# Grouped attention: the f16 parts of the probabilities turned by a transposing DMA, and two sets of score banks

## The reference, cut to the layer that changes

The model has four attention layers and four feed-forward layers on x (16 x 100 x 256) and a context (16 x 1444 x 256). The change is in the third attention (16 query heads of 128, 4 key/value heads).

## Time and profile before

| | before |
|---|---|
| time, median of 3 (range) | 658.17 us (657.17 to 658.25) |
| profiled execution: time, span | 657.64 us, 655.9 us |
| TensorE busy | 606.5 us (92%) |
| VectorE busy | 416.2 us (63%) |
| ScalarE busy | 347.7 us (53%) |
| GpSimd busy | 56.1 us (9%) |
| DMA packets, data | 17316, 40.03 MB |
| grouped attention's exponentials, first and last start | 318.1 us, 528.8 us |

### The profile page before, as it was taken

The page is one execution under the profiler, slowest core; times in us unless marked ns, Lnnn a source line. Parts: engine busy times, 40 slices in busy tenths (PEclk is TensorE's granted clock), DMA queues, the critical chain, the costliest instruction groups (busy, mean ns, idle before and its releaser), DMA issues.

```text
span 655.9 us, 12798 instructions; the slowest of 8 cores (649.5 to 655.9 us)
## 1 busy us (share of the span) xinstructions
PE 606.5 (92%) x5151; PEld 445.3 (68%) x5151; DVE 416.2 (63%) x999; ACT 347.7 (53%) x698; POOL 56.1 (9%) x77
## 2 busy tenths in 40 slices
PE   5699999999998999999899999998999998999995
PEld 3345555556996689755467777654677778998684
DVE  5675556552543555699778886897788864433425
ACT  2988887886312322477565554675655532223330
POOL 3000000000131012300000000000000001671000
PEclk9899999999998989999999999999999997999899
DMA  8920000000158604600000000000000000557300
GB/s 241 306 72 2 2 2 2 2 2 3 33 192 299 209 0 152 234 1 0 1 1 1 1 1 1 1 0 1 1 1 1 1 1 1 176 168 222 89 1 12
DMA packets 17316, 40.03 MB, mean 61 GB/s; under 512 B 1922, under 2 KB 12038, under 8 KB 17002
## 3 DMA queue, kind: packets, MB, share of 16 engines
q1 hardware_dynamic: 17258, 39.22, 18.6%
HBM read 39.01 MB, written 0.20 MB: 60 GB/s over the span
## 4 chain that ended last, share of the span: by engine, by line
PE 77%; ACT 11%; DVE 10%; issue 2%; DVEq 0%; ACTq 0%
PE psum L907 12%; PE psum L1682 8%; PE psum L570 7%; PE psum L554 6%; PE psum L1623 6%; PE psum L914 6%; PE psum L526 5%; ACT g_pr L1783 5%; PE psum L1706 4%; PE psum L1692 3%; PE psum L1282 2%; PE psum L1719 2%; PE psum L1642 2%; PE psum L1669 2%; PE psum L1303 2%
## 5 line engine op out<-in xcount | busy, mean ns | idle before, releaser
L907 PE MATMUL psum<-XT,W 128*128 128x200 f32 x448 | 89.1, 347 | 0.0
L645 ACT ACTIVATE a_pr<-psum 128x800 f32<-128x800 f32 (+1 forms) x96 | 80.1, 836 | 10.9 <-PE psum L554 4.3
L971 POOL TENSOR_TENSOR m_h<-m_hu,m_WB 128x200 f32<-128x200 f32 x56 | 37.0, 664 | 544.3 <-ACT m_WB L959 501.1
L907 PEld LDWEIGHTS psum<-XT,W 128*128 128x128 f32 x448 | 79.8, 199 | 0.1
L1794 ACT ACTIVATE g_pt<-psum 128x500 f16<-128x500 f32 (+1 forms) x96 | 44.4, 499 | 66.1 <-PE psum L1692 66.1
L1682 PE MATMUL psum<-g_KT,g_QT 128*100 128x512 f16 (+1 forms) x288 | 64.6, 369 | 12.3 <-ACT g_pr L1783 11.6
L1623 PE MATMUL psum<-g_Wkv,ctx_parts 128*128 128x512 f16 (+1 forms) x288 | 68.4, 379 | 0.0
L1886 DVE TENSOR_TENSOR g_pt<-psum,g_pt 128x500 f16<-128x500 f32 (+1 forms) x96 | 51.7, 568 | 17.1 <-ACT g_pt L1794 17.0
L1874 DVE TENSOR_REDUCE g_mx<-psum 100x1 f32<-100x512 f32 (+1 forms) x96 | 58.4, 654 | 5.4 <-PE psum L1682 4.6
L1682 PEld LDWEIGHTS psum<-g_KT,g_QT 128*100 128x100 f16 x288 | 33.9, 124 | 38.2 <-ACT g_pr L1783 16.9
L946 ACT ACTIVATE m_th<-psum 128x200 f32<-128x200 f32 x56 | 18.9, 337 | 74.0 <-PE psum L907 74.0
(11 more groups left out here) (276 smaller groups left out, 908.3 us busy)
## 6 DMA issues: line engine op xcount, KB each, us to landing
W<-in_L_W SPq DMA_DIRECT2D x28, 768.0 KB, 4.4
c_values<-in_ctx SPq DMA_DIRECT2D x4, 1280.0 KB
h_ctxT<-in_ctxT SPq DMA_DIRECT2D x2, 1444.0 KB, 12.4
g_Wq<-in_L_Wq SPq DMA_DIRECT2D x1, 2048.0 KB, 15.6
g_Wo<-in_L_Wo SPq DMA_DIRECT2D x1, 2048.0 KB, 23.5
c_values<-in_ctx SPq DMA_DIRECT2D x8, 82.0 KB
h_Wkv<-in_L_WkvT SPq DMA_DIRECT2D x1, 512.0 KB, 10.8
g_raw<-in_L_Wk SPq DMA_DIRECT2D x1, 512.0 KB, 5.8
```

What stands on the lines that cost most here:

```text
L645: nc.scalar.activation(pr[0:m, n % 2, r, :, :], k.psum[0:m, bank:bank + 2, 0:4 * S], ACT.Exp).then_inc(exp_done, 1)
L907: last = nc.tensor.matmul(k.psum[:, at + c % BUF, 0:T], weights.gate_up(first + c, n, w), k.XT[:, w, :], start=(w == 0), stop=(w == DC - 1))
```

```diff
-TAIL = 5
+LAG = 5
+TAIL = LAG + 3
+TROWS = 112
+HL = 3
+LOWER = 2 * BANK
+VSZ = [min(P, M - t * P) for t in range(MT)]
...
-    IN_STEP = {0: [7, 8], 1: [9], 2: [10, 11]}
+    IN_STEP = {0: [7], 1: [8], 2: [9], 3: [10], 4: [11]}
+    sc = lambda n: NS * (n % 2)
...
-    pr = sb("pr", [S, 2, M])
-    pt = sb("pt", [P, 2, 2, MT, 2, S], F16)
+    pr = [shared[0:S, 0:M], sb("pr", [S, M])[:]]
+    hl = [sb(f"hl{n}", [TROWS, 2, MT * P], F16) for n in range(HL)]
+    pt = [sb(f"pt{n}", [P, 2, 2 * MT, TROWS], F16) for n in range(2)]
...
+    def turned_in(eng, n):
+        eng.wait_ge(pt_in[n % 4], 16 * (n // 4 + 1))
+    def run_sp(sp):
+        for n in range(B * H2):
+            sp.wait_ge(ph_ready, n + 1)
+            sp.wait_ge(pl_pool, n + 1)
+            sp.wait_ge(pl_dve, n + 1)
+            wait(sp, o_done, n // 2 - 1)
+            sp.dma_start_transpose(pt[n // 2 % 2][:, n % 2, :, :], hl[n % HL][:].rearrange("p x m -> p (x m)")).then_inc(pt_in[n % 4], 16)
+    def run_pool(pool):
+        for n in range(HL):
+            nc.gpsimd.memset(hl[n][:].bitcast(F32), 0.0).then_inc(blank, 1)
+        for n in range(B * H2):
+            pool.wait_ge(ph_ready, n + 1)
+            nc.gpsimd.tensor_tensor(hl[n % HL][0:S, 1, 0:LOWER], pr[n % 2][:, 0:LOWER], hl[n % HL][0:S, 0, 0:LOWER],
+                                    ALU.subtract).then_inc(pl_pool, 1)
...
         def scores(h, b):
...
-            wait(pe, e_ready, b * H2 + h)
+            wait(pe, e_ready, b * H2 + h - 1)
...
-        def transpose(h, b):
...
-        def values(p, half, b):
+        def values(p, b):
+            wait(pe, ot_ready, b * PAIRS + p)
...
+            for n in range(2):
+                turned_in(pe, b * H2 + 2 * p + n)
             g = 2 * p // GRP
-            for t in range(half * MT // 2, (half + 1) * MT // 2):
+            for t in range(MT):
...
         def head_step(s, b):
             if s < H2:
                 scores(s, b)
-            if 1 <= s < H2 + 1:
-                transpose(s - 1, b)
             for t in IN_STEP.get(s, []):
                 project_values(t, b)
-            if 5 <= s < H2 + 5 and s % 2 == 1:
-                output((s - 5) // 2, b)
-            if 3 <= s < H2 + 3:
-                values((s - 3) // 2, (s - 3) % 2, b)
+            if s % 2 == 1 and 0 <= (s - LAG - 2) // 2 < PAIRS:
+                output((s - LAG - 2) // 2, b)
+            if s % 2 == 1 and 0 <= (s - LAG) // 2 < PAIRS:
+                values((s - LAG) // 2, b)
...
         def exps(h, b):
+            n = b * H2 + h
+            act.wait_ge(nb_ready, n + 1)
+            wait(act, pl_pool, n - 1)
+            wait(act, pl_dve, n - 1)
+            nc.scalar.activation(pr[n % 2], flat(n)[:, 0:M], ACT.Exp, ...
...
+        def probabilities_high(h, b):
+            n = b * H2 + h
+            act.wait_ge(e_ready, n + 1)
+            if n < HL:
+                act.wait_ge(blank, HL)
+            else:
+                turned_in(act, n - HL)
+            nc.scalar.activation(hl[n % HL][0:S, 0, 0:M], pr[n % 2], ACT.Copy).then_inc(ph_ready, 1)
...
-            for g in range(NS):
-                dve.wait_ge(s_done, (b * H2 + h) * NS + g + 1)
-                nc.vector.tensor_reduce(mx[:, h % 2, g:g + 1], k.psum[0:S, SC + g, 0:min(BANK, M - g * BANK)],
+            dve.wait_ge(s_done, n + 1)
+            nc.vector.tensor_reduce(top[:, n % 2:n % 2 + 1], flat(n)[:, 0:M], AX.X, ALU.max).then_inc(top_ready, 1)
...
+        def probabilities_low(h, b):
+            n = b * H2 + h
+            dve.wait_ge(ph_ready, n + 1)
+            nc.vector.tensor_tensor(hl[n % HL][0:S, 1, LOWER:M], pr[n % 2][:, LOWER:M], hl[n % HL][0:S, 0, LOWER:M],
+                                    ALU.subtract).then_inc(pl_dve, 1)
```

More of the change, by code:

```diff
@@ L50 @@
 VALUES = 4 * B * MT * D
-GROUPED = 51200
+GROUPED = 43008
 def equal_runs(sizes, start, end):
@@ L1464, with __init__ @@
     uses_bank = True
-    def __init__(self, k, room, *drams):
+    def __init__(self, k, room, raw_room, *drams):
         self.k, self.drams = k, drams
@@ L1470, in __init__ @@
         self.Wq, self.Wo = sb("Wq", [P, DC, H2 * HD2]), sb("Wo", [P, H2, D])
-        self.raw = sb("raw", [P, 2 * DC, KVW])
+        self.raw = raw_room.sb("g2_raw", [P, 2 * DC, KVW])
         self.Wkv = sb("Wkv", [P, 2, 2, DC, KVW], F16)
@@ L1566, in grouped_attention @@
     LT = 2
-    TB = 5
-    NB = -(-MT // TB)
     NS = -(-M // BANK)
-    SC, TR, OUT, Y = 0, 3, 6, 7
+    OUT, Y = 6, 7
     KB, TA, VB = 0, 3, 6
@@ L1575, in grouped_attention @@
     IN_SLOT = {5: [0], 8: [1], 11: [2], 14: [3], 15: [4], 16: [5], 17: [6]}
-    IN_STEP = {0: [7, 8], 1: [9], 2: [10, 11]}
+    IN_STEP = {0: [7], 1: [8], 2: [9], 3: [10], 4: [11]}
     rows = MSZ + [S] * QI
+    sc = lambda n: NS * (n % 2)
+    flat = lambda n: k.psum[0:S, sc(n):sc(n) + NS, :].rearrange("p g n -> p (g n)")
     sb = lambda name, shape, dt=F32: room.sb(f"g2_{name}", shape, dt)
@@ L1580, in grouped_attention @@
     ln = Layernorm(k, "ln2", room, LN_BANKS)
-    sq = sb("sq", [P, KVW])
+    shared = room.sb("g2_shared", [P, 3 * KVW])
+    sq, nn = shared[:, 0:KVW], shared[:, KVW:3 * KVW].rearrange("p (n d) -> p n d", n=2)
     ssq, lnn, rn = sb("ssq", [P, KV2]), sb("lnn", [P, KV2]), sb("rn", [P, KV2])
-    nn = sb("nn", [P, 2, KVW])
     KT = sb("KT", [P, 2, KV2, M], F16)
@@ L1586, in grouped_attention @@
     V = values_room.sb("g2_V", [P, 2, MT, KVW], F16)
-    pr = sb("pr", [S, 2, M])
-    pt = sb("pt", [P, 2, 2, MT, 2, S], F16)
+    pr = [shared[0:S, 0:M], sb("pr", [S, M])[:]]
+    hl = [sb(f"hl{n}", [TROWS, 2, MT * P], F16) for n in range(HL)]
+    pt = [sb(f"pt{n}", [P, 2, 2 * MT, TROWS], F16) for n in range(2)]
     ot = sb("ot", [P, 2, 2 * S])
-    mx, top, nb = sb("mx", [S, 2, NS]), sb("top", [S, 2]), sb("nb", [S, 2])
+    top, nb = sb("top", [S, 2]), sb("nb", [S, 2])
     total, rs = sb("total", [S, H2]), sb("rs", [S, H2])
@@ L1593, in grouped_attention @@
         sem(n) for n in ("a", "vp", "vh", "v", "sq", "ssq", "ln", "rn", "nn", "ta", "hi", "tar"))
-    s_done, mx_ready, top_ready, nb_ready, e_ready, rs_ready, t_done, ph_ready, pt_ready, o_done, ot_ready, y_done, x_step = (
-        sem(n) for n in ("s", "mx", "top", "nb", "e", "rs", "t", "ph", "pt", "o", "ot", "y", "xs"))
+    s_done, top_ready, nb_ready, e_ready, rs_ready, blank, ph_ready, pl_pool, pl_dve, o_done, ot_ready, y_done, x_step = (
+        sem(n) for n in ("s", "top", "nb", "e", "rs", "blank", "ph", "plp", "pld", "o", "ot", "y", "xs"))
+    pt_in = [sem(f"pt{n}") for n in range(4)]
     def turned_item(j):
@@ L1617, in batches, with products @@
             tail(s, B - 1)
+    def run_sp(sp):
[12 more added lines that the diff above has]
+                                    ALU.subtract).then_inc(pl_pool, 1)
     def run_pe(pe):
-        def products(out, m, t, kv, b):
+        def products(out, m, at, kv, b):
             for c in range(DC):
                 for j, (x, y) in enumerate(PARTS):
-                    last = nc.tensor.matmul(out, k.context.parts[:, b, x, c, MOFF[t]:MOFF[t] + m], gw.Wkv[:, kv, y, c, :],
+                    last = nc.tensor.matmul(out, k.context.parts[:, b, x, c, at:at + m], gw.Wkv[:, kv, y, c, :],
                                             start=(c == 0 and j == 0), stop=(c == DC - 1 and j == 2))
@@ L1634, in project @@
             if j < MT:
-                last = products(k.psum[0:m, bank, :], m, j, 0, b)
+                last = products(k.psum[0:m, bank, :], m, MOFF[j], 0, b)
             else:
@@ L1646, in project_values @@
         def project_values(t, b):
-            m = MSZ[t]
+            m = VSZ[t]
             if t == 0:
@@ L1657, in project_values @@
                 pe.wait_ge(v_ready, b * MT + t - 1)
-            products(k.psum[0:m, VB + t % 2, :], m, t, 1, b).then_inc(vp_done, 1)
+            products(k.psum[0:m, VB + t % 2, :], m, t * P, 1, b).then_inc(vp_done, 1)
         def turn(j, b):
@@ L1662, in turn @@
             pe.wait_ge(nn_ready, b * ITEMS + j + 1)
-            if j < 2:
-                wait(pe, pt_ready, b * H2 * NB)
             wait(pe, ta_read, b * ITEMS + max(0, j - 1))
@@ L1681, in scores @@
                 for j, (q, key) in enumerate(PARTS):
-                    last = nc.tensor.matmul(k.psum[0:S, SC + g, 0:n], QT[:, q, h, :],
+                    last = nc.tensor.matmul(k.psum[0:S, sc(h) + g, 0:n], QT[:, q, h, :],
                                             KT[:, key, h // GRP, g * BANK:g * BANK + n], start=(j == 0), stop=(j == 2))
-                last.then_inc(s_done, 1)
-        def transpose(h, b):
[L1687 to L1694, removed]
-        def values(p, half, b):
[L1697 to L1702, removed]
+            last.then_inc(s_done, 1)
+        def values(p, b):
+            wait(pe, ot_ready, b * PAIRS + p)
+            if p == 0:
+                pe.wait_ge(v_ready, (b + 1) * MT)
+            for n in range(2):
+                turned_in(pe, b * H2 + 2 * p + n)
             g = 2 * p // GRP
```

(55 more changed lines are left out.)

## The result

| | before | after |
|---|---|---|
| time, median (range) | 658.21 us (657.17 to 658.95) | 685.60 us (677.46 to 708.61) |
| ratio of the undisturbed runs | | 1.030 (95%: 1.027 to 1.033) |
| profiled execution: time, span | 657.64, 655.9 us | 678.79, 677.0 us |
| TensorE busy | 606.5 us (92%) | 588.6 us (87%) |
| VectorE busy | 416.2 us | 388.0 us |

What follows compares the result with a forecast made beforehand. The prediction took TensorE to bound the stretch of heads, with one gap per pair. Its terms: 658 - 42 (turns and gap) + 7 (end) + 10 (first five heads) + 4 (waits) = 637 us, range 618 to 695.

Steps and rivals of the forecast that it cites:

- The removal itself: Stretch of heads: with the turns off TensorE, a pair of heads costs it about 7.8 us.
- 2.6 us less; over 16 pairs 42 us: Pairs of heads: turns leave TensorE and two sets of banks hide the gap, from 10.42 us; 42 us gained.
- some waits in step with the others: Waits between engines, place not named: about 4 us given back in all.
- The first five heads of a batch: Heads without values at each batch's start: TensorE held to ScalarE's pace, about 5 us a batch given back.
- The longer end: Last pair: goes through copy, subtraction and DMA before its values, about 7 us more than the turns.
- the way to the other side: Each head's transposing DMA: 6.5 us in sequence, 32 heads lose 42 us, kernel about 705 us; slower given 0.34.
- The engines' times: Per head: ScalarE 3.4 us, VectorE about 3, GpSimd at most 3.6; all under 3.9, GpSimd only just.

Runs made afterwards that it cites:

- both edits: Changed kernel with additions moved ahead of the maximum and the first value tiles' high and low parts written one step later; 662.96 us, in a second run 662.80 us.
- the small DMA: Changed kernel with each head's DMA turning one tile of 128 columns in place of 24, rest zero; 719.14 us, ratio 1.053 (1.016 to 1.090), layer 240.2 us.

## Why the prediction was wrong

Forecast was 637 us, 21 us faster; measured was 3.0% slower, about 20 us. The forecast's range of 618 to 695 us holds the time only because it was wide.

**The main cause:** in two places the new order of work on VectorE, in the second with ScalarE's, closes a sequence of waits through three engines, and TensorE idles in it: 52.6 us of the layer on core 0, against 13.8 before. Of the 39 us between forecast and measurement about 23 lie in the ten heads in the middle of each batch and about 10 in the first five, by the forecast's own terms.

- **The removal itself was right.** TensorE's work in a pair of heads was put at 7.8 us without the turns; it is 8.1 (scores 3.79, values 3.19, output 1.08).
- **The step that failed: "2.6 us less; over 16 pairs 42 us".** It took the busiest engine's sum for the period, with "some waits in step with the others" at 4 us in all. In the middle of a batch the pair went from 10.42 to only 10.21 us, because the change also put VectorE's additions behind the maximum of a head whose scores come after the values. These additions free the one bank into which the next output product goes, so values, scores, maximum, low part, additions and output became one sequence, and TensorE idled 2.15 us a pair. With the additions moved ahead of the maximum the pair took 8.62 us and the layer 13 to 19 us less. Even then the pair is not TensorE's sum but a sequence of ScalarE and VectorE.
- **The first five heads of a batch were mis-sized.** They were put at ScalarE's pace, about 3.4 us a head, which the sum counted as 5 us a batch given back; it was about 5 us a batch more. They took 6.14 us, more than the 5.4 before the change, because the low part of each value tile stood ahead of the next maximum on VectorE and behind the exponentials and the copy of ScalarE: 1.58 + 0.23 + 1.55 + 0.2 + 1.4 + 0.59 + 0.69, less overlaps. With both parts of the tile written a step later the head took 3.46 us, which is the forecast's figure, and the layer 22 us less.
- **The clock had no term.** The granted clock over the layer fell from 1.00 to 0.94 on core 0. Values that stood behind idle time took 4.7 to 5.5 us in place of 3.36; with one output product that is an estimated 7 us of the 18 that the layer lost.
- **The longer end was seen, at 7 us; it is 8.9**, from the last exponentials to the last addition, an estimated 2.3 of it owed to the lower clock. The output of pair 5 waited 4.33 us there for additions on VectorE. With the additions moved ahead of the maximum it still waited 4.34 us: the additions then stood behind the low part of head 14, and a small multiplication between took 1.90 us beside GpSimd. With both edits the end is 17.4 to 19.3 us against 11.8 before, and no DMA stands in its chain on core 0; how the rest divides between the longer lag of the values, this wait and the clock was not tested.
- **Batch 1's body was not in the sum.** It takes in batch 0's end and took 4.8 us more. With the additions first it fell by 2.7 us on core 0; on cores where part of it ran at the lower clock it fell by 1.0. That leaves 2.1 us more than before the change, and their cause stays open.
- **The DMA, feared as the way to the other side at 6.5 us a head, was not the reason.** It landed in 5.1 us, and no engine's wait on core 0 is put down to it; cut to a 24th of its columns it left the layer at 240.2 us against 240.5. The kernel got slower, but not in the way that was written down for it.
- **The engines' times were close.** GpSimd took 2.12 us for 1024 columns (at most 3.6 was said), ScalarE's copy 1.41 (1.5), the maximum 1.66 (1.6).

So the order of work in the two places made the kernel slower, and not the DMA: with both orders changed the layer took 200 to 205 us on 14 cores of two runs and 208 on two, against 240.0 to 242.3 changed and 222.5 before. Cores of nearly full clock spanned 632 to 639 us, against 671 to 677 changed and 650 to 656 before. The whole kernel's medians with both (662.96 and 662.80 us, where the kernel before took 682.35 and 679.14 on the same chips) mix clocks and are no clean measure.

With these two waits away the layer gains 17 to 23 us on those 14 cores, and the forecast was 21. That the two agree is in part luck. On core 0 the ten heads in the middle gained 6.5 and 3.9 us a batch, where the forecast's 2.6 us a pair makes 13. The first five gained 9.8 and 9.2 where it has about 1.6.

What stays open: how much of the end and of the body belongs to the DMA once the two waits are gone, as the small DMA was not run together with both edits. The trace of core 0 speaks against much: one wait of 0.6 us is put down to the DMA.

## What to carry to other kernels

When work leaves the busiest engine, the new period is not its remaining sum: write down for each engine the order of its items in one period, with what each waits for, and add up every closed loop, above all those through a single bank. An addition that only frees a bank belongs ahead of anything in its step that waits for newer work; a small copy of a side stream belongs a step later, ahead of the long instruction and not behind it. Whether the uneven steps (the scores of two heads, then a long run of values) made this loop longer was not tested.

## What the runs showed of the hardware

**VectorE and GpSimd hold each other up.** A multiplication of two columns in SBUF took 228 ns in all 16 places before and in 14 after, but 1.90 us in the two where GpSimd's subtraction had just begun. Timeline of the changed kernel (start us, us, engine, line):

```profile
382.68 2.13 POOL L1636 TENSOR_TENSOR g_hl<-g_shared,g_hl 100x1024 f16<-100x1024 f32 x1 [4.39 <-ACT g_hl L1803]
...
383.10 2.16 DVE L1887 TENSOR_TENSOR g_hl<-g_shared,g_hl 100x420 f16<-100x420 f32 x1
...
406.75 0.60 DVE L1887 TENSOR_TENSOR g_hl<-g_pr,g_hl 100x420 f16<-100x420 f32 x1 [1.07 <-ACT g_hl L1803]
406.80 2.54 POOL L1636 TENSOR_TENSOR g_hl<-g_pr,g_hl 100x1024 f16<-100x1024 f32 x1 [1.57 <-ACT g_hl L1803]
...
407.26 0.16 DVE L1894 RECIPROCAL g_rs<-g_total 100x2 f32<-100x2 f32 x1
407.46 1.90 DVE L1896 TENSOR_SCALAR g_rs<-g_rs,g_undo_v 100x2 f32<-100x2 f32 x1
409.39 1.00 DVE L1902 SCALAR_TENSOR_TENSOR X<-psum,g_rs,X 100x256 f32<-100x256 f32 x2
```

GpSimd ended at 409.34, VectorE's L1896 at 409.36; GpSimd in its turn needed 2.54 us in place of 2.12 beside VectorE's subtraction, which was there first. VectorE's own low part took 0.58 us alone and 2.16 us where GpSimd had begun before it, while the maximum, which reads PSUM, stayed at 1.66. The Trainium skill, GPSIMD Engine Reference, 1. Specifications, says that the two engines share their SBUF interfaces and contend when VectorE has two SBUF inputs or runs in a mode that uses two ports; for the subtraction, with two SBUF inputs, the trace agrees (0.58 and 2.16 us). The changed kernel paid for it 1.7 us at each batch's end; with the additions first the 1.90 us stand in five of the eight pairs of each batch.

**The transposing DMA.** 688,128 bytes from SBUF to SBUF (672 KB as the profile counts, where the plain load has 768) landed in 5.1 us, against 4.6 us for the plain load from HBM. They went in about 2,700 packets ((104,352 - 17,316) / 32), so about 256 bytes each. SyncE was occupied 3.29 us by the issue; with one tile in 24 it was 1.09 us, and the landing took 2.2 us. In the kernel with both edits, at about 4.3 us a head, the DMA engines' share was 0.88 (core 6):

```profile
340.00:361.00 21.00, 21.00 (x146) 15.16 (x146) 16.91 (x22) 12.77 (x15) 9.33 (x4) 1.00 0.88 145
```

That is about 3.8 us of each DMA engine per head, so by this estimate a kernel of less than 3.8 us a head would be held by the DMA. The Trainium skill, DMA: Bandwidth & Descriptors, Latency and other measured facts, gives an effective 261 GB/s for a transposing DMA with a non-contiguous middle dimension, measured on one kernel, and about 350 to 400 GB/s for the contiguous case. By 261 GB/s, as an estimate, the 688,128 bytes would take 2.6 us; the 3.8 us here are 181 GB/s, and the measurement decides.
